# An eight-tile hybrid block: low down products one position later, batch 0's softmax sums inverted on all partitions, row copies over three blocks, one product of pair 1 moved up

### What does this kernel compute?

```python
def _L0_attn_a_ref(x, w_gate, w_up, w_down):        # I = 1376
    s = silu(einsum('bsh,ih->bsi', x, w_gate))
    _, idx = top_k(-abs(s), int(0.5 * I))            # the smaller half of each row is set to 0
    s = flat.at[rows, idx].set(0.0) * einsum('bsh,ih->bsi', x, w_up)
    return einsum('bsi,hi->bsh', s, w_down)

def _L0_attn_b_ref(x, attn_qkvw, attn_qkvb, attn_ow, attn_ob):   # 32 heads of 16
    qkv = x @ attn_qkvw + attn_qkvb
    scores = einsum('bhqd,bhkd->bhqk', q, k) * scale
    ctx = einsum('bhqk,bhkd->bhqd', softmax(scores, axis=-1), v)
    return ctx @ attn_ow + attn_ob

def _L0_ffn_ref(x, ...):                             # I = 1792, 4-bit weights, groups of 128 rows
    gate = silu(dot(x, dequantize(gate_w, gate_s, gate_z)))
    return dot(gate * dot(x, dequantize(up_w, up_s, up_z)), dequantize(down_w, down_s, down_z))

x = x + _L0_attn_a_ref(_layernorm(x), ...)
x = x + _L0_ffn_ref(_layernorm(x), ...)
x = x + _L0_attn_b_ref(_layernorm(x), ...)
x = x + _L0_ffn_ref(_layernorm(x), ...)
```

### What was edited?

There are four parts. (1) In an FFN block the high down products of row tile j stay in position j; the low ones move from position j to j+1 (those of tiles 2 and 3 both stand in position 3), the first position waits for the high part alone and the second for the low part. In each chunk's first block the G2 group stands ahead of U0 instead of behind it. (2) The row copies of the second and the fourth chunk are made after evictions (0,1), (1,0), (1,1) and (2,0) instead of (0,0) to (1,1), GpSimd adds them over three blocks, and TensorE waits for one copy at each position instead of for all four at the first (in the third chunk it still waits for all four). (3) Batch 0's sums lie as 128 partitions x 128 instead of 32 partitions x 512: one reciprocal stands for four, and the spread over 16 partitions a head takes 16 transfers in runs of 512 B instead of 32 in runs of 2 KB. (4) In pair 1 of the first layer VectorE multiplies tile 2's row by its up projection between the two searches instead of after them.

```diff
--- before.py
+++ after.py
@@ -328,6 +328,11 @@
         def rows_of(f, c):
             return CHUNKS * f + c - 1
 
+        ROWS = [((0, 1), (1, 0), (1, 1), (2, 0)), ((0, 0), (0, 1), (1, 0), (1, 1)), ((0, 1), (1, 0), (1, 1), (2, 0))]
+
+        def rows_at(e, n):
+            return (((0, 1), (2, 3), ()) if e == 1 else ((0,), (1, 2), (3,)))[n]
+
         def code_chunk(c):
 
             m, hb, k = c // (HB * QC), c // QC % HB, c % QC
@@ -473,7 +478,9 @@
                     row = 64 * (n % 2) + HD * c
                     sp.dma_start(ctx_t[b][row:row + HD, n // 2, :], weighted[p % 2][32 * c:32 * c + HD, :])                      .then_inc(ctx_moved[p % 2], 16)
                 if b == 0:
-                    sp.dma_start(head_sum[16 * n:16 * n + 16:4, :], weighted[p % 2][HD:P:32, :]).then_inc(ctx_moved[p % 2], 16)
+                    sp.dma_start(head_sum[16 * n:16 * n + 16, 0:P],
+                                 weighted[p % 2][HD:P:32, :].rearrange("c (q n) -> c q n", q=CH))\
+                        .then_inc(ctx_moved[p % 2], 16)
                 elif p < ALL_PAIRS - 1:
                     for c in range(4):
                         row = 64 * (n % 2) + HD * c
@@ -573,8 +580,8 @@
                     .then_inc(aw_lo, 1)
 
             def attn_parts(n):
-                if n < 2:
-                    add_rows(0, ((0, 1), (2, 3))[n])
+                if n < 3:
+                    add_rows(0, rows_at(0, n))
                 if n == 2:
                     pool.wait_ge(attn_w_loaded, 64)
                 for i in {2: (0, 1), 3: (2, 3), 4: (4, 5), 5: (6, 7)}.get(n, (n + 2,) if 6 <= n < FB else ()):
@@ -623,14 +630,15 @@
             pool.wait_ge(s2_full, 3 * 16)
             stack(pool, 4, 1, 3, 4, (0, 1), carrier)
             pool.wait_ge(stacked[4], 48 * 16)
-            pool.wait_ge(inv_ready, CH)
+            pool.wait_ge(inv_ready, 1)
             carrier()
             for m in range(HB):
-                for h in range(8):
-                    pool.dma_start(spread[0][m][HD * h:HD * (h + 1), :],
-                                   head_sum[4 * (8 * m + h):4 * (8 * m + h) + 1, :].unsqueeze(1).to_broadcast([1, HD, CT]))                        .then_inc(inv_moved[m], 16)
+                for q in range(CH):
+                    pool.dma_start(spread[0][m][:, q * P:(q + 1) * P],
+                                   head_sum[32 * m + q:32 * m + 32:CH, 0:P].unsqueeze(1).to_broadcast([8, HD, P]))\
+                        .then_inc(inv_moved[m], 16)
             for m in range(HB):
-                pool.wait_ge(inv_moved[m], 8 * 16)
+                pool.wait_ge(inv_moved[m], CH * 16)
                 pool.tensor_tensor(ctx_t[0][:, m, :], ctx_t[0][:, m, :], spread[0][m], ALU.mult).then_inc(cx_mul, 1)
                 pool.wait_ge(cx_mul, m + 1)
                 split(0, m)
@@ -643,7 +651,7 @@
                 row = 64 + HD * c
                 pool.dma_start(spread[1][HB - 1][row:row + HD, :], head_sums(ALL_PAIRS - 1, c)).then_inc(sums_moved, 16)
             for c in range(CHUNKS):
-                ffn_chunk(1, c, lambda n: add_rows(1 + c, ((0, 1), (2, 3))[n]) if n < 2 else None)
+                ffn_chunk(1, c, lambda n: add_rows(1 + c, rows_at(1 + c, n)) if n < 3 else None)
 
 
         @block.scalar
@@ -789,8 +797,9 @@
                     if n < FB:
                         for k in range(2):
                             evict(m0 + n, n % 2, k, n)
-                            if rows_of(f, c) >= 0 and n < 2:
-                                row_out(rows_of(f, c), 2 * n + k)
+                            e = rows_of(f, c)
+                            if e >= 0 and (n, k) in ROWS[e]:
+                                row_out(e, ROWS[e].index((n, k)))
                     if n >= 1:
                         high(m0 + n - 1, (n - 1) % 2)
                     between(n)
@@ -1156,9 +1165,10 @@
                 for j in range(2):
                     mask(n - 1, j)
                     largest(j)
+                    if n == 1 and j == 0:
+                        product(t)
                 finish(n - 1)
                 if n == 1:
-                    product(t)
                     fill_x(t + 2)
                     normed(t + 3)
                 verify_rows()
@@ -1384,10 +1394,10 @@
                 maxes(t)
                 if t < AHEAD + CH:
                     qkv_evict(1, 8 + t - AHEAD)
-                if 80 <= t - AHEAD < 80 + CH:
+                if t - AHEAD == 80:
                     for i in range(2):
                         dve.wait_ge(ctx_moved[i], moved(SP_PAIRS - 2 + i))
-                    part = head_sum[:, (t - AHEAD - 80) * P:(t - AHEAD - 79) * P]
+                    part = head_sum[:, 0:P]
                     dve.reciprocal(part, part).then_inc(inv_ready, 1)
 
             def divide(m):
@@ -1614,14 +1624,20 @@
                           n - 1 if what in ("U2", "U3") else n, dve_full)
 
                 def down(ib, j):
+                    if ib == 0 and rows_of(f, c) >= 0:
+                        pe.wait_ge(sum_out, CH * rows_of(f, c) + (CH if f == 1 and c == 0 else j + 1))
                     if j == 0:
-                        if ib == 0 and rows_of(f, c) >= 0:
-                            pe.wait_ge(sum_out, CH * (rows_of(f, c) + 1))
-                        pe.wait_ge(hf_lo, m0 + ib + 1)
+                        pe.wait_ge(hf_hi, m0 + ib + 1)
                         if f == 0:
                             pe.wait_ge(q_lo, (H // CW) * (ib + 1))
-                    mm3(ps[:, j, :], [q[:, j * P:(j + 1) * P] for q in h_t[ib % 2]], [q[:, ib, :] for q in fd],
-                        ib == 0, False)
+                    elif j == 1:
+                        pe.wait_ge(hf_lo, m0 + ib + 1)
+                    for part in range(2):
+                        pe.matmul(ps[:, j, :], h_t[ib % 2][0][:, j * P:(j + 1) * P], fd[part][:, ib, :],
+                                  start=ib == 0 and part == 0, stop=False)
+                    for i in ((), (0,), (1,), (2, 3))[j]:
+                        pe.matmul(ps[:, i, :], h_t[ib % 2][1][:, i * P:(i + 1) * P], fd[0][:, ib, :],
+                                  start=False, stop=False)
 
                 def last_down(ib):
 
@@ -1651,6 +1667,8 @@
                 d0 = D_CHUNK * (CHUNKS * f + c)
                 for n in range(FB + 1):
                     for k, (early, late) in enumerate(((0, "U2"), ("G1", "U3"), (1, "G2"), ("U1", "G3"))):
+                        if n == 0 and early == 1:
+                            for_dve(n, late)
                         if n < FB:
                             if early in (0, 1):
                                 for_act(n, early)
@@ -1658,7 +1676,7 @@
                                 if f == 0 and c == 0 and n == 0 and early == "U1":
                                     pe.wait_ge(da_added, TILES - 2)
                                 for_dve(n, early)
-                        if 1 <= n <= FB if k < 2 else n < FB:
+                        if 1 <= n <= FB if k < 2 else n < FB and (n, k) != (0, 2):
                             if between is not None and n == BREAK + 1 and late == "U3":
                                 pe.wait_ge(da_added, TILES)
                             for_dve(n, late)
```

### What does the profiler show before the change?

One profiled execution on the slowest core, in us unless ns is written; L12 is line 12 of the kernel. 1 busy time (PEld: TensorE's weight loads), 2 busy tenths in 40 slices (PEclk: granted clock), 3 DMA queues, 4 the chain that ended last, 5 costly groups with the idle time before them and its releaser, 6 DMA issues.

```text
span 835.4 us, 11806 instructions
## 1 busy us (share of the span) xinstructions
PE 792.2 (95%) x4073; PEld 328.6 (39%) x4073; DVE 682.3 (82%) x1176; ACT 436.2 (52%) x600; POOL 446.1 (53%) x652
## 2 busy tenths in 40 slices
PE   8999999999999889999999999998999899989997
PEld 5545454543344334444533221221223344434443
DVE  7786746869986978898857799999968799878885
ACT  6787557384332354443324587886864544454442
POOL 0387876986560549757665949934811312132211
PEclk9999999999999999999999999999999999999999
DMA  9755553341220510000260103214422000000001
GB/s 366 233 151 153 158 156 93 109 119 47 63 59 6 190 75 1 1 1 1 47 105 5 35 16 72 60 30 53 47 26 26 0 1 1 1 26 26 1 1 51
DMA packets 49338, 54.54 MB, mean 65 GB/s; under 512 B 11661, under 2 KB 40317, under 8 KB 49277
## 3 DMA queue, kind: packets, MB, share of 16 engines
q1 hardware_dynamic: 41980, 47.86, 20.6%
q0 software_dynamic: 7296, 5.91, 4.2%
HBM read 41.02 MB, written 2.10 MB: 52 GB/s over the span
## 4 chain that ended last, share of the span: by engine, by line
PE 56%; DVE 24%; ACT 6%; issue 6%; POOL 4%; DMA 2%; SPq 0%; DVEq 0%; ACTq 0%
PE ps L1597 14%; DVE work L1351 12%; PE ps L1448 11%; PE ps L1450 11%; PE ps L1449 11%; ACT work L672 3%; PE ps L1765 3%; DVE wa L1206 2%; PE ps L1738 2%; DMA x<-in_x 2%; DVE wa L1217 2%; POOL work L545 1%; POOL wa L572 1%; DVE work L971 1%; PE ps L1457 1%
## 5 line engine op out<-in xcount | busy, mean ns | idle before, releaser
L1597 PE MATMUL ps<-work,wf 128*128 128x512 f16 x896 | 230.8, 380 | 9.5 <-ACT wa L761 4.5
L545 POOL TENSOR_TENSOR work<-work 128x512 f16<-128x512 f32 x56 | 64.8, 1158 | 200.5 <-ACT work L770 200.5
L1351 DVE TENSOR_REDUCE work<-ps 128x1 f16<-128x512 f32 x256 | 158.3, 683 | 12.9 <-PE ps L1738 12.9
L841 ACT ACTIVATE wa<-ps 128x1024 f32<-128x1024 f32 x128 | 126.0, 1026 | 48.6 <-PE ps L1751 48.4
L1206 DVE SCALAR_TENSOR_TENSOR wa<-ps,work,wa 128x512 f32<-128x512 f32 x168 | 125.2, 745 | 19.9 <-PE ps L1597 12.4
L1217 DVE SCALAR_TENSOR_TENSOR wa<-ps,work,wa 128x512 f32<-128x512 f32 x168 | 125.3, 746 | 14.2 <-PE ps L1597 7.8
L1597 PEld LDWEIGHTS ps<-work,wf 128*128 128x128 f16 x896 | 84.0, 98 | 124.8 <-DVE wa L1217 10.1
L761 ACT ACTIVATE wa<-ps,work 128x512 f32<-128x512 f32 x112 | 76.1, 679 | 103.5 <-PE ps L1597 103.5
L1448 PE MATMUL ps<-wa,work 128*128 128x512 f16 (+1 forms) x328 | 120.2, 367 | 3.3 <-DVE work L1074 1.5
L1449 PE MATMUL ps<-wa,work 128*128 128x512 f16 (+1 forms) x328 | 120.1, 366 | 0.0
L1450 PE MATMUL ps<-wa,work 128*128 128x512 f16 (+1 forms) x328 | 120.1, 366 | 0.0
(11 more groups left out here) (154 smaller groups left out, 1198.5 us busy)
## 6 DMA issues: line engine op xcount, KB each, us to landing
work<-in_gate_z SPq DMA_DIRECT2D x28, 128.0 KB, 2.9
work<-in_gate_w SPq DMA_DIRECT2D x28, 128.0 KB, 3.0
work<-in_up_z SPq DMA_DIRECT2D x28, 128.0 KB, 2.8
work<-in_up_w SPq DMA_DIRECT2D x28, 128.0 KB, 2.9
work<-in_down_z SPq DMA_DIRECT2D x28, 128.0 KB, 3.0
work<-in_down_w SPq DMA_DIRECT2D x28, 128.0 KB, 2.2
work<-in_down_s SPq DMA_DIRECT2D x28, 128.0 KB, 2.9
work<-in_qkvw SPq DMA_DIRECT2D x1, 3072.0 KB, 12.8
```

The costliest lines, as they stand in the source:

```text
L545: pool.tensor_tensor(h_t[b][1], h_f[b], h_t[b][0], ALU.subtract).then_inc(hf_lo, 1)
L841: act.activation(probs[kb % PB][:, t % 2, :, :], ps[:, 3 + t % 2 * 2:5 + t % 2 * 2, :], ACT.Exp, scale=HD ** -0.5).then_inc(exp_done, 1)
L1351: dve.tensor_reduce(maxima[:, p % 2, at:at + 1], ps[:, r % 3, :], AX, ALU.max).then_inc(max_done, 1)
L1597: mm = pe.matmul(ps[:, bank, :], w[:, g, ib * P:(ib + 1) * P], x_in[part][:, g, :], start=part == 0, stop=part == 1)
```

### What were the times without the change?

| | |
|---|---|
| time, median of 3 runs (lowest to highest) | 838.07 us (835.7 to 838.21) |
| profiled execution: time, span | 837.19 us, 835.4 us |
| TensorE (PE) busy | 792.2 us, 95% of the span |
| VectorE (DVE) busy | 682.3 us, 82% |
| ScalarE (ACT) busy | 436.2 us, 52% |
| GpSimd (POOL) busy | 446.1 us, 53% |
| chain that ended last | PE 56%, DVE 24%, ACT 6%, issue 6%, POOL 4% |

### Did it help?

New time over old: 0.9951, so close to no change.

The changed kernel takes 833.33 us (median of 5 runs, 832.35 to 833.63) against 836.95 us before (median of 5 runs too, 835.7 to 838.21): a ratio of 0.9951, with a 95% interval of 0.9934 to 0.9968, or 3.6 us faster. The prediction was 829.5 us, range 826 to 834.

A forecast was written before the change was run, and what follows sets the result against it. TensorE was taken to bound the kernel, 792 of 835.4 us busy. Attention -3.2, first FFN pass -4, chunk starts -1.5 and pair 1 0 summed to -8.7, so 829.5 us, range 826 to 834.

The forecast's parts named there:

- Attention: Attention, 560 to 580 us: three of four reciprocals go, 27 matmuls at 6.4 per us are regained, clock holds: -3.2 us.
- The low products: First FFN pass: one position's delay covers TensorE's 7.9 us of waits for GpSimd, VectorE takes back about half: -4 us.
- The chunk starts: Second FFN pass, chunk starts: moved G2 products and row copies cut perhaps a third of 4.5 us eviction waits: -1.5 us.
- The product of the first layer's second pair of tiles, moved between VectorE's two searches: Pair 1: the 1.5 us wait for the product goes, but TensorE waits for the prune next: 0 us.
- The feared slow end, 841 us: Spread of the inverses: issue cost follows packets, 31 us instead of 15.2, context splitting about 10 us later; slower 0.03.

### Why was the prediction right in its total, and which steps missed?

The kernel became 3.6 us faster (836.95 to 833.33 us). That is inside the predicted range of 826 to 834 us, but only 0.7 us from its upper edge. The predicted saving was 8.7 us, taken off a first median before of 838.07 us (three runs; with five it was 836.95, which alone brought the forecast time 1.1 us closer). The sum held misses in both directions, so the total is right by the width of the range.

The measured gain has two sources. The first is the FFN code: its low down products one position later, an earlier gate group and later row copies, put alone into the kernel before, took it from 837.05 to 834.9 us. The second is in attention. VectorE takes one reciprocal of 128 x 128 where it took four, at a place where TensorE waits for it, and the time from the first to the last maximum of the scores went from 183.9 to 179.8 us. That is the largest saving of any stretch, but most of it was lost at the end of the program: this part alone took the kernel from 837.05 only to 836.06 us. Its new spread of the sums has 16 fewer transfers issued by GpSimd, and a drain on GpSimd behind its last work took 10.76 us instead of 8.15 us, with the program's end right behind it. With the spread cut into 32 transfers, in the new layout, the drain was back at 8.15 us and the kernel took 829.46 us against 835.9 us for the kernel before. That the saving in attention is VectorE's is shown by putting three reciprocals of the same shape back, with all else left as changed: the kernel took 836.57 us against 837.05 us for the kernel before. What FFN still gave then, the longer drain took.

Against the forecast of 8.7 us, 5.1 us are missing. The first FFN pass gave 2.7 us less than forecast, the end took 2.6 us and the start 1.1 us for which the forecast had nothing. Attention gave 0.9 us more and the chunk starts 0.4 us more.

- **Attention: the mechanism held, the size was low.** The forecast was 3.2 us, from 27 missing matmuls in 20 us at a lowered clock. It was 4.1 us in the changed kernel, and 3.8 us (183.9 to 180.1) with the sums' new layout and the one reciprocal alone. Some 2.2 us of it are VectorE's time itself: with three reciprocals put back, the profiled execution had attention 182.0 us long, and TensorE's waits for the maxima were at 6.2 us, against 6.4 before the change and 4.4 after it. The other 1.9 us go with the clock. It stood at 1.2 instead of 2.4 GHz for 3.4 us in attention in all three profiled kernels with the four reciprocals of the old layout and in none of the others, and 3.4 us at half speed cost up to 1.7 us (an estimate). That this is all of the 1.9 us is argued, not shown. What decides on that drop stays open, since the three put back made TensorE wait at this place again without it in the one execution that was profiled, the fastest of ten.
- **The end: a step that was missing.** The prediction let every saving reach the end. In the kernel before, GpSimd's drain already ended last, 1.9 us behind the landing of the outputs (835.14 against 833.25 us); after the change it ended 4.5 us behind it. So 2.6 us of the saving were given back. With the sums' new layout and the one reciprocal alone, attention was 3.8 us shorter and the kernel only 1.0 us faster (836.06 against 837.05 us).
- **The low products: mis-sized.** TensorE had waited 7.9 us for GpSimd's low parts, and one position's delay was to cover it, with half taken back in the first FFN pass: 4 us. The delay did cover it: that wait fell to 1.5 us. But of the 7.9 us only about 6.5 lay in the first pass (the other 1.4 stood at the starts of the third and fourth chunks), and that pass became only 1.3 us shorter, because VectorE took most of it back: TensorE's waits for its additions to the up sums rose from 2.2 to 7.3 us, all in this pass. The 1.3 us are of one pair of traces: the stretch took 248.3 to 248.7 us in three kernels with the old FFN code and 245.4 to 248.5 us in six with the new. That pass gives VectorE the last pair's pruning and the next chunk's statistics as well as the additions.
- **The chunk starts: the size about right, the reason in part another.** The forecast was 1.5 us for all starts, out of the waits for ScalarE's evictions. The third and the fourth chunk, in whose steady part TensorE had no waits, became 1.0 and 0.9 us shorter, which can only lie at their starts. There TensorE's wait for ScalarE's evictions fell only from 1.0 to 0.7 us and from 1.0 to 0.6 us, and new waits of 0.4 us each for the high part of the hidden values came up. What went whole is a wait of 0.7 us at each start for GpSimd's low part, which the prediction had counted in the first pass. So the later low products did more here than the moved gate group and row copies, and that the size fits is in part luck. The whole FFN change alone took 834.9 us against 837.05 us (ratio 0.9968), 2.2 to 2.7 us where the prediction had 5.5.
- **The product of the first layer's second pair of tiles, moved between VectorE's two searches: nothing shown against it.** The forecast was 0, because VectorE's own order up to the prune is as long as before. With the move alone the kernel took 837.08 us against 837.05 us, with an interval of 1.2 us either way. A later suspicion was that the move brings a clock drop near 70 us that costs about 1 us. Such a drop came in four of six profiled kernels with the move and in one of three without, so this stays open, below the resolution of the run.
- **The feared slow end, 841 us, if GpSimd's cost of issuing a transfer follows its packets and these are four times as many: wrong in its premise.** The queue's packets for the spread went from 1024 for 32 transfers to 768 for 16, which is 32 and 48 a transfer and not four times as many. One transfer followed another every 0.59 us instead of every 0.475 us, and half as many made the spread 9.4 instead of 15.2 us.

Summed by landmarks of the two traces: 4.1 in attention, 1.3, 1.0 and 0.9 in FFN, less 2.6 at the end, less 1.1 before the first FFN pass. That last term lies within the scatter: nine profiled executions reach this point between 176.1 and 179.6 us, the later ones for the most part with a clock drop near 70 us, which the traced execution of the changed kernel had and that of the kernel before had not. It leaves 3.6 us.

### What carries over to other kernels?

Look past the last visible work: compare the start of each engine's last instruction with the end of the span, before and after a change, since an engine that is busy for a quarter of the last stage can still end last. A wait that is moved off one engine is worth what the next one leaves: where a second engine is nearly full in the same stage, size the gain by that engine and not by the wait. And where a full engine in a pipeline takes an occasional long instruction, laying its data over all partitions so that fewer are needed saves about their time: here three reciprocals of 0.94 us gave 2.2 us in attention, and nearly as much again went with the clock. Measure such a part alone before counting on it: this one's 3.8 us in its stretch were 1.0 us in the kernel.

### What did the runs show of the hardware?

GpSimd closes the program with a drain that begins at its last instruction. Its length went with how many transfers it had issued in the whole program, some of them 200 us earlier and more: 10.76 us for 212, 11.42 for 220, 8.15 for 228 and 9.46 for 244, in steps of 0.082 us a transfer with a fall in between, and the same within 0.01 us in each of three kernels with 212 and four with 228. This looks like a place in a ring that is walked at the end; that is argued, not shown, and only four numbers of transfers were tried. The Trainium skill, DMA: Bandwidth & Descriptors, section SWDGE vs HWDGE vs iDMA, says that GpSimd builds the descriptors of its transfers in software and appends them to rings in SBUF. The runs agree so far as GpSimd is busy while it issues (9.4 us for 16 transfers, 19.3 us for 32); the rings themselves appear in no trace here.
